# Last retention row of a decoder layer: the context load placed ahead of the up weights, and the transposes of x2 behind the third output chunk

### What is the reference?

```python
def _msr_forward(x, wqkv, wg, wo, gn_weight, gn_bias):
    q, k, v = ...                                  # 8 heads of 64, rotary on half of each
    scores = jnp.einsum('bhid,bhjd->bhij', q, k) * decay
    ret = jnp.einsum('bhij,bhjd->bhid', scores, v)
    ret = (ret - mean) / jnp.sqrt(var + EPS) * gn_weight + gn_bias   # per head
    return mish(x @ wg.T) * ret @ wo.T

def _L0_xattn_ref(hidden_states, memory_tokens, memory_mask):
    scores = jnp.einsum('bsd,bmd->bsm', hidden_states, memory_tokens) * scale
    attn = jax.nn.softmax(jnp.where(memory_mask[:, None, :], scores, neg_inf), axis=-1)
    return jnp.einsum('bsm,bmd->bsd', attn, memory_tokens)   # 0 where no token is valid

x = _layernorm(x + _L0_attn_ref(x, ...))           # x1
x = _layernorm(x + _L0_xattn_ref(x, ctx_2048, mask_BxS2_bk0))   # x2
x = _layernorm(x + _L0_ffn_ref(x, ...))            # relu(x2 @ w_up + b) @ w_down + b
```

### Which lines change?

In the queue's program of the second but last part, the loads of the up weights move from ahead of the last stock turn (which stores a piece of the down weights) to behind the load of the context. In the last row TensorE runs output chunks 0, 1 and 2, then transposes 0 and 1 of x2, then chunk 3, then transposes 2 and 3; VectorE's residuals, statistics and low parts of x2 are put in a matching order.

```diff
                 if proj:
                     for i in range(NP):
-                        if not more and i == NP - 1:
-                            sp.wait_ge(g_done, NP * B)
-                            sp.wait_ge(v_done, NC * B)
-                            sp.wait_ge(stock.stored, 16 * NF)
-                            for k in range(NK):
-                                for a, w in enumerate((w1_h, w1_l)):
-                                    sp.dma_start(w[:, k, :].rearrange("p (f c) -> p f c", f=4).bitcast(F32),
-                                                 wsc[4 * k:4 * k + 4, a].rearrange("f p c -> p f c")).then_inc(up_in, 16)
                         turn(i)
                 if proj and not more:
                     sp.wait_ge(t_done, 2 * NP * B)
                     sp.wait_ge(s_done, (NC - 1) * B)
                     memory.load_context(sp, 0, ctxT, ctx_in, mask)
+                    sp.wait_ge(g_done, NP * B)
+                    sp.wait_ge(v_done, NC * B)
+                    sp.wait_ge(stock.stored, 16 * NF)
+                    for k in range(NK):
+                        for a, w in enumerate((w1_h, w1_l)):
+                            sp.dma_start(w[:, k, :].rearrange("p (f c) -> p f c", f=4).bitcast(F32),
+                                         wsc[4 * k:4 * k + 4, a].rearrange("f p c -> p f c")).then_inc(up_in, 16)
@@ TensorE, last_row
                 for c in range(NC):
                     memory.read_memory(pe, 0, c)
-                project_out(b, 0)
+                for c in range(NC - 1):
+                    project_out(b, c)
                 memory.transpose_x2(pe, 0, 0)
                 memory.transpose_x2(pe, 0, 1)
-                project_out(b, 1)
+                project_out(b, NC - 1)
                 memory.transpose_x2(pe, 0, 2)
                 memory.transpose_x2(pe, 0, 3)
-                project_out(b, 2)
-                project_out(b, 3)
@@ VectorE, last_row
                 memory.statistics(dve, 0, mlink)
                 residual(b, 0)
+                residual(b, 1)
+                row_stats(b, 0)
+                residual(b, 2)
                 memory.x2_lo(dve, 0, 0)
                 memory.x2_lo(dve, 0, 1)
-                residual(b, 1)
-                row_stats(b, 0)
-                memory.x2_lo(dve, 0, 2)
-                memory.x2_lo(dve, 0, 3)
-                residual(b, 2)
                 row_stats(b, 1)
                 row_stats(b, 2)
                 residual(b, 3)
+                memory.x2_lo(dve, 0, 2)
+                memory.x2_lo(dve, 0, 3)
                 layer_norm(b, link)
```

### What does the profiler show before the change?

One profiled execution on the slowest core, in us unless ns is written; L12 is line 12 of the kernel. 1 busy time (PEld: TensorE's weight loads), 2 busy tenths in 40 slices (PEclk: granted clock), 3 DMA queues, 4 the chain that ended last, 5 costly groups with the idle time before them and its releaser, 6 DMA issues.

```text
span 1477.8 us, 20240 instructions
## 1 busy us (share of the span) xinstructions
PE 1408.1 (95%) x7200; PEld 1148.2 (78%) x7200; DVE 806.2 (55%) x1483; ACT 474.1 (32%) x820; POOL 325.1 (22%) x300
## 2 busy tenths in 40 slices
PE   8689999999999999855999999999999999999998
PEld 6578888888888888734888888888888888888886
DVE  4668787878787878863125334343253343423413
ACT  4415252534343443412222323223223223222221
POOL 4524444343434343400101001001020010010200
PEclk9889999999999999977999999999999999999999
DMA  6321414141424242732601102002010020020000
GB/s 224 117 98 60 139 66 151 67 147 69 142 71 128 80 131 79 277 123 85 218 1 33 35 0 68 0 0 68 0 39 28 0 68 0 0 68 0 29 0 29
DMA packets 61245, 108.45 MB, mean 73 GB/s; under 512 B 10144, under 2 KB 10272, under 8 KB 61216
## 3 DMA queue, kind: packets, MB, share of 16 engines
q1 hardware_dynamic: 61216, 108.07, 22.2%
HBM read 74.49 MB, written 33.55 MB: 73 GB/s over the span
## 4 chain that ended last, share of the span: by engine, by line
PE 52%; DMA 1%; DVE 0%; issue 0%; POOL 0%; SPq 0%; POOLq 0%; DVEq 0%
PE pdn L1427 8%; PE pup L1427 8%; PE pup L1428 8%; PE pdn L1429 8%; PE pup L1429 8%; PE pdn L1428 8%; PE acc L275 1%; PE acc L221 1%; DMA wd_l<-w_scratch 1%; PE acc L236 0%; PE acc L237 0%; PE acc L265 0%; PE acc L264 0%; PE acc L244 0%; PE acc L252 0%
## 5 line engine op out<-in xcount | busy, mean ns | idle before, releaser
L1549 DVE TENSOR_TENSOR hid_l<-hid,hid_h 128x512 fp32r<-128x512 f32 x128 | 94.5, 739 | 427.4 <-ACT hid_h L1517 427.3
L1516 ACT ACTIVATE hid<-pup,bup_s 128x512 f32<-128x512 f32 x128 | 88.2, 689 | 521.6 <-PE pup L1429 521.6
L1427 PE MATMUL pup<-x_h,w_h 128*128 128x512 f32 x512 | 204.5, 399 | 6.9 <-PEq L485 6.9
L1427 PE MATMUL pdn<-wd_h,hid_h 128*128 128x512 f32 x512 | 205.7, 402 | 3.1 <-DMA wd_l<-w_scratch 3.1
L1428 PE MATMUL pup<-x_h,w_l 128*128 128x512 f32 x512 | 203.1, 397 | 0.0
L1429 PE MATMUL pup<-x_l,w_h 128*128 128x512 f32 x512 | 203.0, 396 | 0.0
L1429 PE MATMUL pdn<-wd_l,hid_h 128*128 128x512 f32 x512 | 202.7, 396 | 0.0
L1428 PE MATMUL pdn<-wd_h,hid_l 128*128 128x512 f32 x512 | 202.6, 396 | 0.0
L1427 PEld LDWEIGHTS pup<-x_h,w_h 128*128 128x128 f32 x512 | 96.7, 189 | 30.3 <-issue 7.3
L1427 PEld LDWEIGHTS pdn<-wd_h,hid_h 128*128 128x128 f32 x512 | 96.2, 188 | 25.8 <-issue 3.5
L1429 PEld LDWEIGHTS pup<-x_l,w_h 128*128 128x128 f32 x512 | 96.5, 189 | 23.7
(11 more groups left out here) (201 smaller groups left out, 2580.9 us busy)
## 6 DMA issues: line engine op xcount, KB each, us to landing
w_scratch<-pc_hl SPq DMA_DIRECT2D x32, 512.0 KB, 3.6
pc_w<-in_ss SPq DMA_DIRECT2D x64, 128.0 KB, 3.0
pc_q<-in_qs SPq DMA_DIRECT2D x32, 256.0 KB, 2.8
x_tok<-in_x SPq DMA_DIRECT2D x8, 1024.0 KB, 5.3
x_scratch<-x_tok SPq DMA_DIRECT2D x8, 1024.0 KB, 10.4
x_raw<-x_scratch SPq DMA_DIRECT2D x8, 1024.0 KB, 5.6
out<-z_out SPq DMA_DIRECT2D x30, 256.0 KB, 2.1
x_raw<-in_xT SPq DMA_DIRECT2D x7, 1024.0 KB, 8.3
```

Of the source, the lines that this page charges most:

```text
L1427: nc.tensor.matmul(dst, lh, rh, start=first, stop=False)
L1516: nc.scalar.activation(hid[:, f % 2, :], pup[f % 2][:, :], ACT.Relu, bias=bup_s[:, f:f + 1])
L1549: return nc.vector.tensor_tensor(dst, a, hi.bitcast(F32), ALU.subtract)
```

### How fast was the old version?

| | |
|---|---|
| median of 3 runs | 1477.0 us (1476.48 to 1478.31) |
| the profiled execution: its own time, and its span | 1479.69 us, 1477.8 us |
| TensorE busy in the span | 1408.1 us, 95% |
| VectorE / ScalarE / GpSimd busy | 806.2 / 474.1 / 325.1 us |
| 620 to 700 us: TensorE busy, of 80 us | 43.03 us |
| 620 to 700 us: granted clock of TensorE, by slices of 10 us | 0.87, 0.50, 0.94, 0.74, 0.84, 0.74, 0.77, 0.71 |
| 710 to 770 us: TensorE busy, granted clock | 60.00 of 60 us, 1.00 |

### Did it help?

The edit saved 0.96% of the run time.

The changed kernel takes 1463.62 us (median of 4 runs, 1461.42 to 1464.97) against 1477.65 us (4 runs, 1476.48 to 1478.86) for the kernel before beside it: a ratio of 0.9904, 95% interval 0.9886 to 0.9921, or 14.0 us less. The profiled execution took 1464.97 us, with a span of 1463.0 us.

What follows compares the result with a forecast made beforehand. TensorE was taken to be bound by waits between the seven pipelined rows and the feed-forward rows; 7.9 + 7 - 2 = 12.9 us, less 1 for friction, gave 1465 us. No range was given; the likeliest miss was half of one gain.

Steps and rivals of the forecast that it cites:

- the context: TensorE's wait ahead of the memory scores: they start some 7.9 us earlier, not 12.0, as VectorE is busy until 626.88.
- the wait for x2: Last row on TensorE: two output chunks fill the 6.8 us wait; with two transposes moved, 7 us in sum.
- friction: Allowance on the whole sum of gains, tied to no place in the kernel: 1 us less gain.
- the mask: SyncE's queue: landing at 634.8 us before, it should land near 625.5 us, following the store that ends at 621.07.
- The tail: VectorE, last residual to layer norm: two low-part subtractions of 0.69 us and the copy ahead give back about 2 us.
- The rival: SyncE's queue: up weights delay row store and x_tok load, residuals and chunks wait some 15 us, near 1481 us; no chance given.
- The feed-forward rows: Phase after the changed stretch: nearly saturated, they change nothing in the forecast sum.

Runs made afterwards that it cites:

- the order alone: The full change with SyncE's queue left as before, so only TensorE's and VectorE's orders are new, against the kernel before: 1471.42 us, ratio 0.9961.
- the queue alone: The kernel before with only SyncE's queue changed, the context load ahead of the eight up-weight loads: 1468.43 us, ratio 0.9943.

### Why was the prediction right, and where its sizes were off?

The change takes 14.0 us off 1477.65 us because TensorE idles less at two places of the last retention row. Its wait for the context is 7.8 us shorter (12.0 to 4.2 us); and two output chunks fill 5.55 of the 7.0 us for which it had waited for x2, so that the matmuls behind that wait no longer run at the lower clock (1.85 us more). The prediction had 1465 us, or 11.9 us less, by the same two waits and without the clock. The terms, measured as stretches of the traces on TensorE, come to 2.1 us more than that: 1.2 us by the wait for x2, 0.5 us by a smaller loss at the end and 0.6 us by less friction, with 0.1 us less from the context. That the miss is so small is in part luck, as two of the steps below show.

- **The context was late because it was queued behind eight weight loads of 1 MB.** The forecast said that the scores over the context would start 7.9 us earlier, not the full 12.0, since VectorE would be busy with the moments of a head pair's retention output for as long. The size is right: with the change the stretch up to these scores is 7.81 us shorter, and VectorE takes up the context 0.11 us after those moments. But the mask, on which the context's first steps wait, was to land near 625.5 us, well before VectorE was free. It landed near 626.7 us, as VectorE came free; a later landing would have eaten into the gain. The mask, 8 KB, took 6.8 us from issue to landing behind the weights and 3.3 us ahead of them. The Trainium skill says in "DMA: Bandwidth & Descriptors" (Queues, rings and completion order) that each DMA engine takes a queue's descriptors in ring order; these two landings agree. The shorter landing makes 3.5 of the 7.8 us. The other 4.3 us lie in the issuing: the store and the three context loads ahead of the mask took the queue 6.7 us to issue behind the weights and 2.4 us ahead of them. With the queue's order alone changed the kernel took 1468.43 us (ratio 0.9943), and by the trace 7.52 us less.

- **The wait for x2 was to be filled with two output chunks, worth 7 us with the transposes moved.** The mechanism was right and this term was 1.2 us too small, by two errors that partly cancel. TensorE gets from the last matmul of output chunk 0 to that of chunk 3 in 10.61 instead of 18.80 us, 8.19 us less. The forecast let all 6.8 us of the wait vanish; but x2 comes no sooner (its transposes start 7.22 us after chunk 0's last matmul, and 7.19 us before the change), and the 24 matmuls of two chunks, 0.23 us apart, are only 5.5 us of work. So 5.55 us of idle time are gone (6.96 us between chunk 0 and the transposes before, 1.41 us now ahead of chunk 2, both by start times, with 0.23 us for the matmul ahead). Another 0.79 us are the last two transposes, which now stand behind the last chunk. The rest, 1.85 us, are matmuls and transposes that ran slowly after the idle time and now run at the full clock; the forecast left these out. With 28 dummy matmuls in the wait, in the old order, the transposes and the chunk behind them took 3.70 instead of 5.50 us, 1.80 us less, with the granted clock at 1.00 instead of 0.65: the clock is the reason, not the order.

- **The tail was to give back about 2 us.** From the last matmul of chunk 3 to the first up matmul it takes 8.86 us, 1.53 us more than the 7.33 us before, by the cause named: two low-part subtractions of 0.69 us stand between the last residual and the layer norm on VectorE. With these put behind the norm, the stretch was back at 7.34 us.

- **1 us was taken off for friction.** From the memory scores to the end of chunk 0 it takes 0.44 us longer (28.84 instead of 28.40 us). Most of it lies in the last matmuls over the context and the first of chunk 0, which still start 0.43 us apart where before they had come to 0.35 and then 0.23 us. It is not clear of scatter: three runs with unchanged code up to there took 27.93 to 28.45 us.

- **The rival was that the weights would now hold up the x1 store and the load of x_tok, the residual input of row 7, by some 15 us.** They do: the queue waits 11.0 us for that store instead of 6.0 us, and x_tok is issued at 654.71 us, as late as before (654.04 us), while its users have moved 8 us ahead. But it only makes an output chunk wait 1.2 us in a stretch that x2 limits anyway. With the order alone changed, x_tok was in time and the stretch from chunk 0 to chunk 3 took 10.64 us, no shorter than the 10.61 us of the full change.

The four stretches add up to 7.81 - 0.44 + 8.19 - 1.53 = 14.03 us, as they must, being cut from one timeline. The parts, run apart, add as well: 7.52 us by the queue alone and 6.48 us by the order alone, 14.00 us together. They are additive because each shortens a different wait in one chain on TensorE. The feed-forward rows change nothing: from the first up matmul to the first down matmul, which waits for its weights, it takes 11.38 us before and 11.04 to 11.13 us in the five other traces, so that wait moves with the turn; and from the first up matmul to the end of the execution it takes 787.4 us before and 787.0 us after.

### What carries over to other kernels?

When a wait ahead of the bounding engine ends with a small transfer, look at what was issued ahead of it on the same queue, and when the large transfer there is needed; but count only up to the next thing that the consumer is busy with. Work moved into an idle stretch of TensorE is worth the idle time that it fills, which is no more than its own length (here 5.5 us of work in a wait of 7.0 us), plus what the slow matmuls behind the wait cost, so read the durations of the rows just after the wait too. For what is put on a chain's end, try whether it can stand behind the step that the end hangs on: here two subtractions made the last stretch 1.5 us longer only by their place in VectorE's order.

### What did the runs show of the hardware?

After 6.8 us without a matmul, TensorE's rows were at half speed: output matmuls started 0.43 us apart, and 0.23 us apart where the wait was filled, which are the levels of 1.2 and 2.4 GHz; the granted clock was 0.65 over the 5.5 us behind the wait. "TensorE: Matmul & The Clock Gate" of the Trainium skill (Wait — 56ns, not 53.3ns?) has 426.7 and 215.7 ns for 512 columns at these levels; the slow spacing here agrees, and the fast one is some 5% longer. With the change, behind the wait of 4.2 us ahead of the memory scores the matmuls also started 0.43 us apart, so the shorter wait did not spare the slow start there. Behind eight loads of 1 MB on the same queue the issuing slowed too: the same four issues took 6.7 us there and 2.4 us ahead of those loads.

The profiled executions differ by up to 2.6 us in when they reach the changed code (611.93 to 614.57 us), more than the two smaller effects here, 1.5 us at the end of the phase and 1.8 to 1.9 us of slow matmuls. Both were read as stretches between two instructions of one trace; single times could not have shown them.
